# An LSTM's recurrent product with h as the stationary operand in four column strips

## The diff under test

The roles in the recurrent product are swapped. The stationary operand is now a window of 32 columns made of 8 columns of h's high part, 8 zeros, 8 columns of the low part and 8 zeros. It is loaded into each of four strips of 32 columns of the array, and each strip streams its own 256 columns of the weights past it: 32 hidden units for each of 8 gate slices. There are two cuts of two slices each instead of three, and 64 matmuls a step. The products now stand with the batch on the partitions, so VectorE turns each 32x32 square back into SBUF; beside the turned squares ScalarE places the projection, and one reduction sums the high part, the low part and the projection. The seeding of the PSUM banks is gone, and the scales lose the factor that made up for the doubled columns.

```diff
-    CUTS = ((0, 1), (1, 3), (3, 4))
-    CUT_TILE = (0, 4, 12)
+    CUTS = ((0, 2), (2, 4))
+    CUT_TILE = (0, 8)
...
+    QUADS, ROWS = 4, 32
+    SLICES = GATES * WIDTHS[0]
+    SLOT = ROWS
+    BLOCK = SLOT + N
+    WINDOW = 5 * N
...
-        h_parts = [sb(f"h_parts{i}", [P, K, 2, N], fp16) for i in range(2)]
+        h_win = [sb(f"h_win{i}", [P, K, WINDOW], fp16) for i in range(2)]
+        turned = [sb(f"turned{i}", [P, C * SLICES, BLOCK], fp32) for i in range(2)]
...
+        def window(u, k):
+            return h_win[u % 2][:, k, N:N + ROWS]
+        def parts_of(u, slices, part):
+            at = (1 + 2 * part) * N
+            return h_win[u % 2][:, slices, at:at + N]
...
-            def recur(cut, of, parts, first=0, end=None):
-                for i, n in list(enumerate(cut_tiles(cut)))[first:end]:
-                    for k in range(*CUTS[of]):
-                        for w in (wh_hi, wh_lo):
-                            m = nc.tensor.matmul(rec[cut][:, i * COLS:(i + 1) * COLS], w[:, k, n * P:(n + 1) * P],
-                                                 parts[:, k, :, :].rearrange("p s b -> p (s b)")
-                                                 .unsqueeze(1).broadcast_to([P, COLS // (2 * N), 2 * N]),
-                                                 start=False, stop=True, skip_group_check=True)
+            def recur(cut, u, chunks, first=False):
+                for k in chunks:
+                    for i, w in enumerate((wh_hi, wh_lo)):
+                        cols = cut_columns(w, cut)[:, k, :, :].rearrange("p g (q c) -> p (g q) c", c=P)
+                        for j in range(QUADS):
+                            rows = slice(j * ROWS, (j + 1) * ROWS)
+                            m = nc.tensor.matmul(rec[cut][rows, 0:SLICES * ROWS].rearrange("p (g f) -> p g f", g=SLICES),
+                                                 window(u, k), cols[:, :, rows],
+                                                 start=(first and k == chunks[0] and i == 0), stop=True,
+                                                 skip_group_check=True)
...
                         pe.wait_ge(s_h[0], steps)
-                        recur(0, 0, h_in)
-                        pe.wait_ge(s_seeded, steps)
-                        recur(1, 0, h_in)
+                        recur(0, u + 1, lower, first=True)
+                        pe.wait_ge(s_turned, pe.snap(steps * C))
+                        recur(1, u + 1, lower[:1], first=True)
                         pe.wait_ge(s_h[1], steps)
-                        recur(0, 1, h_in)
-                        recur(1, 1, h_in, 0, K)
-                        pe.wait_ge(s_h[2], steps)
-                        recur(0, 2, h_in).then_inc(s_rec[0], 1)
-                        recur(1, 1, h_in, K, 2 * K)
-                        recur(1, 2, h_in).then_inc(s_rec[1], 1)
-                        for of in range(C):
-                            m = recur(2, of, h_in)
-                        m.then_inc(s_rec[2], 1)
+                        recur(0, u + 1, upper).then_inc(s_rec[0], 1)
+                        recur(1, u + 1, lower[1:])
+                        recur(1, u + 1, upper).then_inc(s_rec[1], 1)
...
-            def seed(cut, step):
...
+            def place(step, u):
+                return nc.scalar.activation(turned[u % 2][:, :, SLOT:BLOCK],
+                                            proj[:, ds(step % RING, 1), :, :].rearrange("p t n b -> p (t n) b"),
+                                            ACT.Copy).then_inc(s_placed, 1)
...
                         tanh_gates(0, turns[0])
+                        tanh_gates(1, turns[1])
+                        tanh_cell(0, turns[0])
+                        tanh_cell(1, turns[1])
...
-                        seed(0, step + 1)
...
+                        place(step + 1, u + 1)
...
+            def turn_gates(cut, step, u):
                 dve.wait_ge(s_rec[cut], step + 1)
-                nc.vector.tensor_reduce(summed[cut][:, :].rearrange("p (n b) -> p n b", b=N),
-                                        rec_parts(cut).rearrange("p n s b -> p n b s"),
+                nc.vector.transpose(turned[u % 2][:, cut * SLICES:(cut + 1) * SLICES, 0:SLOT],
+                                    rec[cut][:, 0:SLICES * ROWS].rearrange("p (g f) -> p g f", g=SLICES)).then_inc(s_turned, 1)
+            def sum_gates(cut, step, u):
+                if cut == 0:
+                    dve.wait_ge(s_placed, step + 1)
+                dve.wait_ge(s_turned, step * C + (C + cut + 1))
+                nc.vector.tensor_reduce(summed[cut][:, :].rearrange("p (g r) -> p g r", g=SLICES),
+                                        turned[u % 2][:, cut * SLICES:(cut + 1) * SLICES, :].rearrange("p g (s r) -> p g r s", r=N)[:, :, :, 0:2 * 2 + 1:2],
                                         axis=AX.X, op=ALU.add).then_inc(s_summed, 1)
...
-                        sum_gates(0, step)
+                        turn_gates(0, step, u)
+                        sum_gates(0, step, u)
+                        turn_gates(1, step, u)
+                        sum_gates(1, step, u)
                         cell_products(0, turns[0])
                         new_cell(0, turns[0])
-                        sum_gates(1, step)
-                        new_h(0, u, turns[0])
                         cell_products(1, turns[1])
-                        split_h(0, u, turns[0])
-                        new_cell(1, turns[1])
-                        sum_gates(2, step)
-                        new_h(1, u, turns[1])
-                        cell_products(2, turns[2])
-                        split_h(1, u, turns[1])
-                        new_cell(2, turns[2])
...
-                        new_h(2, u, turns[2])
-                        split_h(2, u, turns[2])
+                        new_h(0, u, turns[0])
+                        new_cell(1, turns[1])
+                        split_h(0, u, turns[0])
+                        new_h(1, u, turns[1])
+                        split_h(1, u, turns[1])
```

More of the change, by code:

```diff
@@ L58, in lstm_residual_kernel @@
     FIRST_PAIRS = PAIRS + 1
-    COLS = 2 * 2 * N
-    assert K == 4 and GROUPS == PIECES and D == H and ST * N == P and 2 * CW == 512 and XRING * 2 == BLOCKS
+    QUADS, ROWS = 4, 32
[3 more added lines that the diff above has]
+    WINDOW = 5 * N
+    assert K == 4 and GROUPS == PIECES and D == H and ST * N == P and 2 * CW == 512 and SLOT == ROWS and XRING * 2 == BLOCKS
     H_EXP, TOP_EXP, LEAST = 14, 14, 2.0 ** -60
@@ L155, in lstm_residual_kernel @@
         p_set = pb("p_set", [P, 512], fp32)
-        def rec_parts(cut):
-            return rec[cut][:, 0:GATES * WIDTHS[cut] * COLS].rearrange("p (n s b) -> p n s b", s=COLS // N, b=N)[:, :, 0:2, :]
-        XT_BANKS = [bank[:, 0:K * P] for bank in (p_xt, *rec)]
+        p_spare = pb("p_spare", [P, 512], fp32)
+        def window(u, k):
[3 more added lines that the diff above has]
+            return h_win[u % 2][:, slices, at:at + N]
+        XT_BANKS = [bank[:, 0:K * P] for bank in (p_xt, p_spare, *rec)]
         PROJ_BANKS = (p_proj, p_out)
@@ L190, in lstm_residual_kernel @@
         s_h0_added = sem("h0_added")
-        s_bank_set = sem("bank_bits_set")
         s_x_scaled = sem("x_scaled")
@@ L199, in lstm_residual_kernel @@
         s_proj = sem("proj_ready")
-        s_seeded = sem("seeded")
+        s_placed = sem("projection_placed")
+        s_turned = sem("products_turned")
         s_rec = [sem(f"rec{v}") for v in range(C)]
@@ L289, in _ @@
             pool.wait_ge(s_scales, 1)
-            for cut in (0, 2):
+            for cut in (0,):
                 for g0, g1, by in ((0, 3, half_scale), (3, 4, scale)):
@@ L373, in _ @@
             pe.wait_ge(s_xt, XT_RING * PIECES)
[L375 to L379, removed]
             pe.wait_ge(s_wx_split, 1)
@@ L383, in _ @@
                 project_pair(i, i)
-            for cut, (first, end) in ((1, (1, 3)), (2, (3, 4))):
+            for cut, (first, end) in ((0, (1, 2)), (1, (2, 4))):
                 pe.wait_ge(s_wx_split, cut + 1)
@@ L402, in _ @@
             project_pair(PAIRS, 0)
-            pe.wait_ge(s_seeded, 1)
+            pe.wait_ge(s_h0_added, 1)
             w_reg, x_reg = pe.alloc_register("w_at"), pe.alloc_register("x_at")
@@ L424, in _ @@
                     for u in range(UNROLL):
-                        h_in = h_parts[(u + 1) % 2]
                         steps = pe.snap(step0 + (u + 1))
+                        lower, upper = range(0, 2), range(2, 4)
                         pe.wait_ge(s_h[0], steps)
-                        recur(0, 0, h_in)
-                        pe.wait_ge(s_seeded, steps)
-                        recur(1, 0, h_in)
+                        recur(0, u + 1, lower, first=True)
+                        pe.wait_ge(s_turned, pe.snap(steps * C))
+                        recur(1, u + 1, lower[:1], first=True)
                         pe.wait_ge(s_h[1], steps)
-                        recur(0, 1, h_in)
```

(40 more changed lines are left out.)

## The computation

```
xW = einsum('ntd,dg->ntg', x, Wx) + b         # N=8, T=512, D=512, 4H=2048
def step((prev_h, prev_c), xw_t):
    a = xw_t + prev_h @ Wh                    # (8,512) @ (512,2048)
    i, f, o = sigmoid(a[:, :H]), sigmoid(a[:, H:2*H]), sigmoid(a[:, 2*H:3*H])
    g = tanh(a[:, 3*H:])
    next_c = f * prev_c + i * g
    next_h = o * tanh(next_c)
return x + hs                                 # hs: all next_h, (8,512,512)
```

## The kernel as it stood

| what | value |
|---|---|
| time, median of 3 runs | 2266.74 us (2266.3 to 2267.74) |
| span of the profiled execution | 2263.8 us |
| TensorE busy (matmuls) | 2089.0 us, 92% |
| VectorE busy | 1485.2 us, 66% |
| ScalarE busy | 1224.9 us, 54% |
| recurrent matmuls (L342) | 65536, 1743.9 us busy |
| chain that ended last, by engine | PE 78%, DVE 10%, ACT 4% |

### One profiled run, no edit

One profiled execution on the slowest core, in us unless ns is written; L12 is line 12 of the kernel. 1 busy time (PEld: TensorE's weight loads), 2 busy tenths in 40 slices (PEclk: granted clock), 3 DMA queues, 4 the chain that ended last, 5 costly groups with the idle time before them and its releaser, 6 DMA issues.

```text
span 2263.8 us, 168780 instructions
## 1 busy us (share of the span) xinstructions
PE 2089.0 (92%) x69276; PEld 1982.5 (88%) x69276; DVE 1485.2 (66%) x9529; ACT 1224.9 (54%) x5507; POOL 105.6 (5%) x96
## 2 busy tenths in 40 slices
PE   0079999999999999999999999999999999999997
PEld 0069999999999999999999999999999999999987
DVE  2466666666666666666666666666666666666665
ACT  0045555555556555555555555555555555555554
POOL 0020000000000000000000000000000000000000
PEclk9999999999999999999999999999999999999999
DMA  9700000000000000000000000000000000000000
GB/s 166 131 2 1 1 9 9 9 9 9 9 0 9 9 9 9 9 9 2 8 9 9 9 5 5 2 3 5 5 5 5 5 4 1 5 6 5 6 5 9
DMA packets 17868, 29.80 MB, mean 13 GB/s; under 512 B 6552, under 2 KB 6568, under 8 KB 16816
## 3 DMA queue, kind: packets, MB, share of 16 engines
q1 hardware_dynamic: 17840, 29.41, 6.7%
HBM read 21.00 MB, written 8.39 MB: 13 GB/s over the span
## 4 chain that ended last, share of the span: by engine, by line
PE 78%; DVE 10%; ACT 4%; issue 3%; SPq 2%; DMA 2%; ACTq 1%; DVEq 0%
PE rec L342 63%; PE p_proj L329 7%; PE p L329 6%; ACT tanh_c L549 2%; DVE products L733 2%; DMA x_rows<-in_x_dram 2%; DVE gates L741 2%; DVE h_parts L755 2%; DVE h_now L756 1%; SPq L236 1%; DVE h_parts L762 1%; PE p_out L320 1%; ACT gates L543 1%; DVE most_parts L648 1%; DVE wx_lo L609 1%
## 5 line engine op out<-in xcount | busy, mean ns | idle before, releaser
L342 PE MATMUL rec<-h_parts,wh_parts 128*128 128x32 f16 x65536 | 1743.9, 176 | 48.1 <-DVE h_parts L762 40.1
L342 PEld LDWEIGHTS rec<-h_parts,wh_parts 128*128 128x128 f16 x65536 | 1690.2, 96 | 98.8 <-DVE h_parts L762 55.9
L549 ACT ACTIVATE tanh_c<-gates 128x8 f32<-128x8 f32 (+1 forms) x1536 | 324.3, 211 | 503.6 <-DVE gates L741 488.5
L724 DVE TENSOR_REDUCE summed<-rec 128x32 f32<-128x64 f32 (+1 forms) x1536 | 371.7, 242 | 186.3 <-PE rec L342 171.2
L755 DVE TENSOR_TENSOR h_parts<-products,tanh_c 128x8 f16<-128x8 f32 (+1 forms) x1536 | 282.3, 184 | 263.4 <-ACT tanh_c L549 151.2
L557 ACT ACTIVATE h_hist<-h_parts 128x64 f16 x512 | 244.6, 478 | 313.9 <-DVE h_parts L762 313.9
L733 DVE SCALAR_TENSOR_TENSOR products<-gates 128x24 f32<-128x24 f32 (+1 forms) x1536 | 294.3, 192 | 173.9 <-ACT gates L543 170.9
L543 ACT ACTIVATE gates<-summed 128x32 f32<-128x32 f32 (+1 forms) x1536 | 367.5, 239 | 14.4 <-DVE summed L724 12.3
L507 ACT ACTIVATE rec<-proj 128x64 f32 (+2 forms) x1539 | 358.9, 233 | 9.2 <-issue 0.3
L762 DVE TENSOR_TENSOR h_parts<-h_now,h_parts 128x8 f16<-128x8 f32 (+1 forms) x1536 | 278.2, 181 | 17.9
L741 DVE SCALAR_TENSOR_TENSOR gates<-products 128x8 f32<-128x8 f32 (+1 forms) x1536 | 261.0, 170 | 17.8
(11 more groups left out here) (92 smaller groups left out, 758.2 us busy)
## 6 DMA issues: line engine op xcount, KB each, us to landing
out_dram<-out_rows SPq DMA_DIRECT2D x256, 32.0 KB, 1.6
proj<-in_L_cond_Wx_dram SPq DMA_DIRECT2D x4, 1024.0 KB, 7.8
wh_parts<-in_x_dram SPq DMA_DIRECT2D x8, 512.0 KB, 28.6
x_rows<-in_x_dram SPq DMA_DIRECT2D x8, 512.0 KB
proj<-in_L_cond_Wh_dram SPq DMA_DIRECT2D x4, 1024.0 KB, 34.6
x_rows<-in_x_dram SPq DMA_DIRECT2D x128, 32.0 KB
b_rows<-in_L_cond_b_dram SPq DMA_DIRECT2D x1, 8.0 KB
h_rows<-in_cond_dram SPq DMA_DIRECT2D x1, 16.0 KB
```

The costliest lines, as they stand in the source:

```text
L342: m = nc.tensor.matmul(rec[cut][:, i * COLS:(i + 1) * COLS], w[:, k, n * P:(n + 1) * P], parts[:, k, :, :].rearrange("p s b -> p (s b)") . ...
L549: nc.scalar.activation(tanh_c[cut][:, :], gates[cut][:, GATES * GC[cut]:(GATES + 1) * GC[cut]], ACT.Tanh, scale=0.5).then_inc(s_tanh_c, 1)
L724: nc.vector.tensor_reduce(summed[cut][:, :].rearrange("p (n b) -> p n b", b=N), rec_parts(cut).rearrange("p n s b -> p n b s"), axis=AX.X, ...
```

## Measured

The kernel now needs 6.4% more time.

The changed kernel takes 2412.8 us (2412.5 to 2413.7) against 2266.7 us: 146 us slower, ratio 1.0643 with a 95% interval of [1.0629, 1.0658].

What follows compares the result with a forecast made beforehand. The loop through h was to bound the changed kernel: 0.8, 1.55 and 1.7 us sum to 4.05, taken as 4.15 us a step, 25 us more in all, giving 2290 us, range 2150 to 2620.

Steps and rivals of the forecast that it cites:

- The terms put at nothing: All 512 steps: one loop of 4.15 us, 0.05 us more per step, 25 us in all, no term for longer steps.
- That the strips overlap and TensorE stops being the bound: Recurrent product: 64 matmuls at least 27 ns apart, so TensorE needs 2.4 us a step and no longer bounds it.
- The loop of 4.1 us: Loop through h after the change: matmuls with hand-over 0.8, turnings and sums 1.55, eight links 1.7; 4.1 us in all.
- The step before: Kernel before: 128 recurrent matmuls in 3.37 us, six projection matmuls and a quarter of a turning, about 4.1 us.
- That TensorE alone bounded the kernel before: Kernel before, where the change acts: TensorE bounds it, busy for 392 of 400 us.

## Looking back

### Why the prediction had the direction right and the size wrong

**The main cause of the outcome.** After the change a step is as long as the loop through h, in which TensorE's 40 matmuls, two turnings, two sums and the cell update follow one another: 4.07 us undisturbed, against ordinary steps of 4.00 us in the mean before. And as TensorE now waits 1.4 us in each step, whatever stops VectorE in the loop costs its full length, and TensorE's lower clock comes on top. Three disturbances were taken out of the changed kernel at once: its register moves were put at the start of the step, GpSimd's operations cut from 512 to 16 columns, and spare matmuls added in the last 32 steps, which held the clock up. It then took 2246.3 us instead of 2412.8. The kernel before, with GpSimd's operations cut likewise, took 2208.9 us instead of 2266.7, and TensorE then never stood from 600 to 1000 us. So the 146 us are 37.5 us of the loop itself, and 166.5 us of disturbances after the change less 57.9 us before it, to within the 5 us by which chips differ. With only two of the eight squares of each turning left, the changed kernel took 2215.5 us, below the kernel before, and an ordinary step fell by the 0.30 us that the turnings and sums lost: VectorE's new work lies in the loop with its full length.

**The terms put at nothing: the step that failed.** The forecast was one loop, the same in all 512 steps, 0.05 us longer than the step before and 25 us in all. Three things that lengthen some steps were left out of the sum without a reason, and they make 109 of the 121 us by which it fell short (166.5 less 57.9 us).

GpSimd's three operations per block are the largest. In the kernel before, too, VectorE instructions of 0.17 us took 1.01 and 0.94 us beside them, but TensorE had matmuls to run for part of that time and stood for 0.68 and 0.60 us:

```profile
277.16 1.04 POOL L280 TENSOR_TENSOR x_parts<-x_scaled,ones 128x512 f16<-128x512 f32 x1 [62.28 <-PE p_xt_low L313]
277.21 1.01 DVE L762 TENSOR_TENSOR h_parts<-h_now,h_parts 128x16 f16<-128x16 f32 x1
...
278.29 0.96 PE L342 MATMUL rec<-h_parts,wh_parts 128*128 128x32 f16 x32 [0.68 <-DVE h_parts L762]
278.34 1.16 POOL L283 TENSOR_TENSOR x_parts<-x_scaled,x_parts 128x512 f16<-128x512 f32 x1
278.58 0.94 DVE L755 TENSOR_TENSOR h_parts<-products,tanh_c 128x8 f16<-128x8 f32 x1 [0.27 <-ACT tanh_c L549]
...
279.85 1.97 PE L342 MATMUL rec<-h_parts,wh_parts 128*128 128x32 f16 x72 [0.60 <-DVE h_parts L762]
```

After the change TensorE stands for 2.88 and 0.65 us in such a place, and cutting these operations to 16 columns took 91 us off the changed kernel, where it took 56 us off the kernel before. VectorE's register moves, which now stand ahead of the new h of the first half: putting them at the start of the step took off 56 us. TensorE's clock in the last 32 steps, where there is no projection: it was 0.66 in the mean, and holding it at 1.00 with spare matmuls took off 29 us. The first two could be seen in the trace and the code of before; the clock could not, for in the last steps of the kernel before it is 1.00 (from 2140 to 2250 us).

**That the strips overlap and TensorE stops being the bound: right, its price right by luck.** The forecast was at least 27 ns from the start of one matmul to the next, and the mean is 26 ns; TensorE's busy time fell by 587 us. But there is no such least distance between the strips: four matmuls start within 0.01 us, and the next four 0.11 us later, as long as one 256-column matmul alone needs. A quarter of 0.11 us happens to be near 27 ns. The Trainium skill (TensorEngine Tiling (Array Packing), Key Properties) says that different tiles can run in parallel; the trace agrees, with four starts within 0.01 us.

**The loop of 4.1 us: right.** Forecast 0.42 us for a turning and 0.35 us for a sum, measured 0.44 and 0.37; forecast 4.1 us for the whole, measured 4.07.

**The step before: 0.1 us too long, and nearly made up for.** The prediction built it from 3.37 us for the 128 recurrent matmuls, the six matmuls of the projection and part of a turning, about 4.1 us. But the 3.37 us run to the end of the last matmul. The matmuls start 25 ns apart, not 27, and the one behind them starts 3.21 us after the first (which starts at 1185.08 us):

```profile
1188.29 0.27 PE L329 MATMUL p_proj<-xt_hi,wx_hi 128*128 x1
```

An ordinary step took 4.00 us. That 4.1 agreed with the mean of all steps, 4.09 us, was luck, for that mean holds the waits caused by GpSimd. The new step was taken as 4.15 us, 0.08 us above the 4.07 measured, so the two errors nearly cancel: 0.05 us more per step was forecast, 0.07 measured without the disturbances.

**That TensorE alone bounded the kernel before: too simple.** In its last 32 steps it has no projection, 0.66 us less work for TensorE, and this is TensorE's timeline there:

```profile
2198.45 3.76 PE L342 MATMUL rec<-h_parts,wh_parts 128*128 128x32 f16 x128
2202.42 3.66 PE L342 MATMUL rec<-h_parts,wh_parts 128*128 128x32 f16 x128 [0.21 <-DVE h_parts L762]
2206.28 3.66 PE L342 MATMUL rec<-h_parts,wh_parts 128*128 128x32 f16 x128 [0.21 <-DVE h_parts L762]
```

The steps are 3.97 and 3.86 us long, 3.94 in the mean of 32, hardly shorter than the 4.00 with the projection, and TensorE waits for h. The loop through h, with the recurrent matmuls in it, was thus almost as long as TensorE's work all along. By these steps, taking the projection off TensorE would have won no more than 0.06 us a step. The recurrent matmuls are another matter, since they are part of the loop: what halving them would win with no new work on VectorE was not measured.

### What to carry to other kernels

In a recurrent kernel a busy engine and the loop can be equally long: look for a stretch in which the busy engine has less to do beside the loop (here the last 32 steps, without the projection) and see whether the steps get shorter there; that is what taking such work off it can win. Work inside the loop has to be priced together with what replaces it. Work that leaves the busy engine for one that sits in the loop costs its full length. And when a change brings a loop to the surface, its sum needs the disturbances too, read from the trace of before: the instructions that now and then take six times their usual time, the register moves between two links. The clock of an engine that will stand more is a risk to be named, though the trace of before may not show it.

### What the runs showed of the hardware

- VectorE instructions of 0.17 us with both inputs in SBUF took 0.94 to 1.03 us when a GpSimd operation of 1.04 to 1.16 us had started up to 0.24 us before them. Cutting GpSimd's operations from 512 to 16 columns, 28 times three operations of about 1 us, took 73 us off GpSimd's own busy time (103.8 to 31.0 us) and 91 us off the kernel. TensorE's clock was lower after such waits (0.50 from 1189.0 to 1191.2 us, after waits of 2.88 and 0.65 us); what the waits and what the clock cost was not separated.
- With 32-column stationary operands in four strips, four 256-column matmuls start within 0.01 us of each other, and the next four 0.11 us later.
- TensorE's clock fell in the last 32 steps too, whose longest waits are about 2 us: it was 0.66 in the mean. With six spare matmuls a step, and waits of about 1.4 us, it was 1.00, and the kernel 29 us faster.
- Turning 32x32 squares of fp32 from PSUM costs 0.444 us for 256 columns and 0.251 us for 64: from these two, 1.0 ns a column over about 0.19 us.
- One or two register moves on VectorE's queue ahead of an instruction in the loop cost 0.12 and 0.29 us a time; at the start of the step, where VectorE waits for TensorE, they cost the ordinary steps nothing, and the kernel took 56 us less.
